# Expert jobs with the rows as stationary operand and the weights read in place

## The diff under test

The rows are now the stationary operand of the first two products, and the expert's w1 and w3 are the moving one, read from the big buffer at an offset that a register holds; the copies of the weights and the padding fall away. The product of both halves (`hid`) then has the rows on its partitions, so TensorE turns it in three pieces, together with the rows of a later job, and ScalarE takes all four pieces out of PSUM with one copy. The product with w2 for job J is issued in the step of job J + 2 instead of J + 1. AHEAD goes from 12, 6, 5, 5 to 12, 5, 4, 4. In the preparation the scaling of the rows moves from VectorE to ScalarE, 16 comparisons become 2, and 32 matmuls become 16; the places at which the preparation and the recurrence stand between the jobs shift by a job or two.

```diff
@@ -919,25 +917,25 @@
-                    'logits': 13, 'softmax': 13, 'exp': 13, 'top': 14, 'first': 15, 'second': 16, 'ranks': 17, 'weigh': 16,
-                    'scale': 17, 'slots': 18, 'spread': 19, 'number': 20, 'ids': 20, 'experts': 21}
-        ADDS_IN_LAST = (5, 6)
-        AHEAD = [ROWS, 6, 5, 5]
+                    'logits': 13, 'softmax': 14, 'exp': 14, 'top': 15, 'first': 15, 'second': 16, 'ranks': 16, 'weigh': 17,
+                    'scale': (17, 18), 'slots': 17, 'spread': 18, 'lanes': (19, 20), 'number': 20, 'ids': 21, 'experts': 21}
+        ADDS_IN_LAST = (4, 6)
+        AHEAD = [ROWS, 5, 4, 4]
...
         def gather_pool(J):
 
@@ -1162,7 +1174,7 @@
             if J == 0:
                 g.wait_ge(s_store, STORES * B)
             if J >= ROWS:
-                g.wait_ge(s_rTp, J - ROWS + 1)
+                g.wait_ge(s_tp, turns(J - ROWS))
             g.indirect_dma_start(rows[:, J % ROWS, :], None, xs_d[m],
                                  bass.IndirectOffsetOnAxis(ap=id_in[:, m % 2, s:s + 1], axis=0)).then_inc(s_row[J % ROWS], 16)
 
@@ -1195,34 +1207,67 @@
 
 
 
-        def turn_rows_tensor(J):
+
+
+        def steps(m, t):
+
+            return (JOBS + 2) * m + t + 2
+
+        def turns(J):
+
+            m, s = divmod(J, JOBS)
+            return steps(m, s - 1)
+
+        def turn_tensor_step(m, t):
             pe = nc.tensor
-            pe.wait_ge(s_row[J % ROWS], 16 * (J // ROWS + 1))
-            if J:
-                pe.wait_ge(s_rT, J)
-            pe.transpose(ps[:, BK_R, 0:P], rows[:, J % ROWS, :], ident[:, :]).then_inc(s_rTp, 1)
+            n = steps(m, t)
+            if n >= 2:
+                pe.wait_ge(s_t, n - 1)
+            if 0 <= t - 1 < JOBS:
+                J = JOBS * m + t - 1
+                pe.wait_ge(s_hid, J + 1)
+                for c in range(len(HC)):
+                    ins = pe.transpose(ps[:, BK_R, P * c:P * c + P], hid[:, J % 2, P * c:P * c + P], ident[:, :])
+            if t + 1 < JOBS:
+                J = JOBS * m + t + 1
+                pe.wait_ge(s_row[J % ROWS], 16 * (J // ROWS + 1))
+                ins = pe.transpose(ps[:, BK_R, 3 * P:4 * P], rows[:, J % ROWS, :], ident[:, :])
+            ins.then_inc(s_tp, 1)
+
+        def turn_scalar_step(m, t):
+            a = nc.scalar
+            n = steps(m, t)
+            a.wait_ge(s_tp, n)
+            if 0 <= t - 1:
+                a.wait_ge(s_AB, 2 * (JOBS * m + min(t, JOBS)))
+            if 0 <= t - 3:
+                a.wait_ge(s_yp, JOBS * m + t - 2)
+            c0, c1 = 0 if 0 <= t - 1 < JOBS else 3, 4 if t + 1 < JOBS else 3
+            a.activation(turned[:, n % 2, c0:c1, :].rearrange("p c l -> p (c l)"), ps[:, BK_R, P * c0:P * c1], ACT.Copy).then_inc(s_t, 1)
 
         def up_tensor(J):
             pe = nc.tensor
-            pe.wait_ge(s_rT, J + 1)
-            for w, (copied, bank, taken) in enumerate(((s_w1, BK_A, s_silu), (s_w3, BK_B, s_hid))):
-                pe.wait_ge(copied, J + 1)
-                if J:
-                    pe.wait_ge(taken, J)
-                for c in range(len(HC)):
-                    ins = pe.matmul(ps[:, bank, P * c:P * c + P], wj[:, J % WJS, w, P * c:P * c + P], rowsT[:, J % 2, :],
-                                    start=True, stop=True)
-                ins.then_inc(s_AB, 1)
+            m, s = divmod(J, JOBS)
+            n = steps(m, s - 1)
+            e = pe.value_load(job_expert[0:1, m % 2, s:s + 1], min_val=0, max_val=NE - 1)
+            pe.wait_ge(s_t, n)
+            if J:
+                pe.wait_ge(s_silu, J)
+            pe.matmul(ps[:, BK_A, 0:HID], turned[:, n % 2, 3, :], w13[:, bass.ds(e, 1), 0, :].squeeze(1), start=True, stop=True).then_inc(s_AB, 1)
+            if J >= 2:
+                pe.wait_ge(s_hid, J - 1)
+            pe.matmul(ps[:, BK_B + J % 2, 0:HID], turned[:, n % 2, 3, :], w13[:, bass.ds(e, 1), 1, :].squeeze(1), start=True, stop=True).then_inc(s_AB, 1)
 
         def down_tensor(J):
             pe = nc.tensor
             m, s = divmod(J, JOBS)
+            n = steps(m, s + 1)
             e = pe.value_load(job_expert[0:1, m % 2, s:s + 1], min_val=0, max_val=NE - 1)
-            pe.wait_ge(s_hid, J + 1)
+            pe.wait_ge(s_t, n)
             if J:
                 pe.wait_ge(s_y, J)
             for c, (h0, hw) in enumerate(HC):
-                ins = pe.matmul(ps[:, BK_Y, 0:P], hid[0:hw, J % 2, P * c:P * c + P], w2s[0:hw, bass.ds(e, 1), c, :].squeeze(1),
+                ins = pe.matmul(ps[:, BK_Y, 0:P], turned[0:hw, n % 2, c, :], w2s[0:hw, bass.ds(e, 1), c, :].squeeze(1),
                                 start=(c == 0), stop=(c == len(HC) - 1))
             ins.then_inc(s_yp, 1)
 
@@ -1232,16 +1277,18 @@
             if J == 0:
                 pe.wait_ge(s_ww, 16 * 5)
                 pe.wait_ge(s_A, PAIRS * GROUPS)
+                pe.wait_ge(s_E, GROUPS * GH)
             if s == 0:
                 pe.wait_ge(s_job, m + 1)
-                turn_rows_tensor(J)
-            if s + 1 < JOBS:
-                turn_rows_tensor(J + 1)
+                turn_tensor_step(m, -1)
             up_tensor(J)
-            if s:
-                down_tensor(J - 1)
+            turn_tensor_step(m, s)
+            if s >= 2:
+                down_tensor(J - 2)
             between_tensor(m, s)
             if s == JOBS - 1:
+                turn_tensor_step(m, JOBS)
+                down_tensor(J - 1)
                 down_tensor(J)
 
...
-        def take_rows_scalar(J):
-            a = nc.scalar
-            a.wait_ge(s_rTp, J + 1)
-            if J >= 2:
-                a.wait_ge(s_AB, 2 * (J - 1))
-            a.activation(rowsT[:, J % 2, :], ps[:, BK_R, 0:P], ACT.Copy).then_inc(s_rT, 1)
-
-        def gate_scalar_job(J):
+        def silu_scalar(J):
             a = nc.scalar
             a.wait_ge(s_AB, 2 * J + 1)
             if J >= 2:
                 a.wait_ge(s_hid, J - 1)
-            a.activation(silu[:, J % 2, :], ps[:, BK_A, 0:HP], ACT.Silu).then_inc(s_silu, 1)
+            a.activation(silu[:, J % 2, :], ps[:, BK_A, 0:HID], ACT.Silu).then_inc(s_silu, 1)
 
         def take_out_scalar(J):
             a = nc.scalar
@@ -1290,34 +1330,18 @@
                 a.wait_ge(s_ret[J % OUTS], 16 * (J // OUTS))
             a.activation(ysb[:, J % OUTS, :], ps[:, BK_Y, 0:P], ACT.Copy).then_inc(s_y, 1)
 
-        def take_w3_scalar(J):
-            a = nc.scalar
-            m, s = divmod(J, JOBS)
-            e = a.value_load(job_expert[0:1, m % 2, s:s + 1], min_val=0, max_val=NE - 1)
-            if J >= WJS:
-                a.wait_ge(s_AB, 2 * (J - WJS + 1))
-            a.activation(wj[:, J % WJS, 1, :], w13[:, bass.ds(e, 1), 1, :].squeeze(1), ACT.Copy).then_inc(s_w3, 1)
-
...
         def job_scalar(J):
-            a = nc.scalar
             m, s = divmod(J, JOBS)
             if s == 0:
-                if J == 0:
-                    a.wait_ge(s_ww, 16 * 5)
-                    a.wait_ge(s_pad, 1)
-                a.wait_ge(s_job, m + 1)
-                take_w3_scalar(J)
-                take_w3_scalar(J + 1)
-                take_rows_scalar(J)
-            if s + 1 < JOBS:
-                take_rows_scalar(J + 1)
-            gate_scalar_job(J)
-            if s:
-                take_out_scalar(J - 1)
-            if s + 2 < JOBS:
-                take_w3_scalar(J + 2)
+                turn_scalar_step(m, -1)
+            silu_scalar(J)
+            turn_scalar_step(m, s)
+            if s >= 2:
+                take_out_scalar(J - 2)
             between_scalar(m, s)
             if s == JOBS - 1:
+                turn_scalar_step(m, JOBS)
+                take_out_scalar(J - 1)
                 take_out_scalar(J)
 
...
-        def take_w1_vector(J):
-
+            for k in range(2):
+                if s == at["scale"][k]:
+                    scale_scalar(m + 1, k)
+            if s == at["spread"]:
+                prepare_scalar(m + 1, "high")
+
+        def mix_vector(J):
             v = nc.vector
             m, s = divmod(J, JOBS)
-            e = v.value_load(job_expert[0:1, m % 2, s:s + 1], min_val=0, max_val=NE - 1)
-            if J >= WJS:
-                v.wait_ge(s_AB, 2 * (J - WJS) + 1)
-            v.tensor_copy(wj[:, J % WJS, 0, :], w13[:, bass.ds(e, 1), 0, :].squeeze(1)).then_inc(s_w1, 1)
-
-        def mix_vector(J):
-            v = nc.vector
             v.wait_ge(s_silu, J + 1)
             v.wait_ge(s_AB, 2 * J + 2)
             if J >= 2:
-                v.wait_ge(s_yp, J - 1)
-            v.tensor_tensor(hid[:, J % 2, :], silu[:, J % 2, :], ps[:, BK_B, 0:HP], MUL).then_inc(s_hid, 1)
+                v.wait_ge(s_tp, steps(*divmod(J - 2, JOBS)) + 1)
+            v.tensor_tensor(hid[:, J % 2, 0:HID], silu[:, J % 2, :], ps[:, BK_B + J % 2, 0:HID], MUL).then_inc(s_hid, 1)
 
         def job_vector(J):
             v = nc.vector
             m, s = divmod(J, JOBS)
-            if s == 0:
-                if J == 0:
-                    v.wait_ge(s_ww, 16 * 5)
```

(121 more changed lines are left out.)

41 lines of the change are left out of this document (12 added, 29 removed).

## The program it belongs to

```python
scores = softmax(xf @ gate_w.T)                  # 2048 tokens, 8 experts
sel = top_k(scores + expert_bias, 2)             # two experts for each token
# rows sorted by expert, each scaled by its score
for e in range(8):
    h = silu(xe @ w1[e]) * (xe @ w3[e])          # 128 -> 352
    out += h @ w2[e]                             # 352 -> 128
```

## Where the time went without the edit

| what | value |
|---|---|
| median of 3 runs | 667.46 us |
| the profiled execution, its own time | 665.79 us |
| span of the profile | 664.0 us |
| granted TensorE clock, mean over the span | 0.838 |
| TensorE (PE) busy | 514.8 us, 78% |
| VectorE (DVE) busy | 392.5 us, 59% |
| ScalarE (ACT) busy | 309.3 us, 47% |
| GpSimd (POOL) busy | 307.5 us, 46% |

### One profiled run, no edit

The page is one execution under the profiler, slowest core; times in us unless marked ns, Lnnn a source line. Parts: engine busy times, 40 slices in busy tenths (PEclk is TensorE's granted clock), DMA queues, the critical chain, the costliest instruction groups (busy, mean ns, idle before and its releaser), DMA issues. The chain is left out here.

```text
span 664.0 us, 13296 instructions
## 1 busy us (share of the span) xinstructions
PE 514.8 (78%) x4369; PEld 401.5 (60%) x4385; DVE 392.5 (59%) x953; ACT 309.3 (47%) x636; POOL 307.5 (46%) x321
## 2 busy tenths in 40 slices
PE   2756887898798688788787889877769786798882
PEld 1433465565465455677776757876655785687771
DVE  4656979968969986352772536467263737434322
ACT  1553687667575465535433433542423454244440
POOL 3121464554454267255426354653451664546651
PEclk9865599679677677887877999988779989789997
DMA  5055244233299001101301210121210013122123
GB/s 132 11 130 81 65 82 92 69 61 77 71 241 203 31 16 24 63 29 39 96 17 41 84 33 15 39 70 55 96 27 14 25 40 97 33 96 73 41 43 108
DMA packets 36453, 44.13 MB, mean 66 GB/s; under 512 B 5900, under 2 KB 31012, under 8 KB 36388
## 3 DMA queue, kind: packets, MB, share of 16 engines
q1 hardware_dynamic: 30500, 31.22, 18.5%
q0 software_dynamic: 5888, 12.07, 7.4%
HBM read 26.43 MB, written 15.86 MB: 64 GB/s over the span
## 5 line engine op out<-in xcount | busy, mean ns | idle before, releaser
L1213 PE MATMUL ps<-rowsT,wj 128*128 128x128 f32 x1104 | 163.4, 300 | 31.2 <-DVE hid L1364 12.8
L1213 PEld LDWEIGHTS ps<-rowsT,wj 128*128 128x128 f32 x1104 | 149.9, 212 | 39.1 <-issue 34.6
L1174 POOL DMA_INDIRECT token_out<-ysb,id_out x92 | 93.8, 1019 | 121.5 <-ACT ysb L1291 104.5
L845 POOL TENSOR_TENSOR PP<-PP,E 128x512 f32<-128x512 f32 x64 | 84.5, 1320 | 105.9 <-ACT PP L799 105.8
L1364 DVE TENSOR_TENSOR hid<-silu,ps 128x384 f32<-128x384 f32 x92 | 50.8, 552 | 134.3 <-PE ps L1213 54.8
L1166 POOL DMA_INDIRECT tiled<-scaled_rows,id_in x92 | 92.3, 1003 | 40.2 <-issue 22.2
L799 ACT ACTIVATE PP<-A,feps 128x1024 f32<-128x1024 f32 x80 | 92.0, 1151 | 36.4 <-DVE A L762 36.1
L762 DVE TENSOR_SCALAR A<-ps 128x1024 int32<-128x1024 int32 x80 | 96.5, 1216 | 20.8 <-PE ps L669 20.4
L1225 PE MATMUL ps<-room,hid 128*128 x552 | 88.4, 300 | 11.5 <-ACT ysb L1291 9.1
L1225 PEld LDWEIGHTS ps<-room,hid 128*128 128x128 f32 x552 | 75.9, 208 | 18.6 <-issue 16.8
L1291 ACT ACTIVATE ysb<-ps 128x128 f32<-128x128 f32 x92 | 25.6, 278 | 113.0 <-PE ps L1225 71.4
(11 more groups left out here) (195 smaller groups left out, 652.5 us busy)
## 6 DMA issues: line engine op xcount, KB each, us to landing
QS<-parts SPq DMA_DIRECT2D x24, 192.0 KB
KS<-parts SPq DMA_DIRECT2D x24, 192.0 KB
parts<-room SPq DMA_DIRECT2D x32, 128.0 KB, 2.4
scaled_rows<-xT SPq DMA_DIRECT2D x8, 512.0 KB
yb<-token_out SPq DMA_DIRECT2D x8, 512.0 KB, 3.8
room<-in_L_ffn_w_dram SPq DMA_DIRECT2D x2, 1408.0 KB, 12.6
tiled<-scaled_rows,id_in POOLq DMA_INDIRECT x92
token_out<-ysb,id_out POOLq DMA_INDIRECT x92
```

Of the source, the lines that this page charges most:

```text
L845: g.tensor_tensor(w, w, E[:, hh % 4, :], MUL).then_inc(s_PD, 1)
L1174: g.indirect_dma_start(yr_d[m], bass.IndirectOffsetOnAxis(ap=id_out[:, m % 2, s:s + 1], axis=0), ysb[:, J % OUTS, :], None).then_inc(s_ret ...
L1213: ins = pe.matmul(ps[:, bank, P * c:P * c + P], wj[:, J % WJS, w, P * c:P * c + P], rowsT[:, J % 2, :], start=True, stop=True)
```

## A guess before measuring

The prediction took the rows' round trip (copy, return, gather, turn) to bound the kernel, one job to a loop after the change. Before 667, fourth group +88, third +69, borders -9: 815 us, range 750 to 865.

## Timing with the edit

Slower: a run takes 19.8% more time than it did.

The kernel after takes 800.28 us, the median of 10 runs (795.21 to 808.17); the kernel before, in 10 runs, 668.05 us. The ratio is 1.198, with a 95% interval of 1.192 to 1.203: 132 us slower. The profiled execution has a span of 791.6 us, against 664.0.

The account below looks back on a forecast made before the run.

Parts of the forecast that it names:

- The length of the loop: One job's round trip after the change: 5.4 us, turn 0.33, three down products 0.93, hand-overs 0.4, about 7.0 us.
- The fourth group: Last group of 23 jobs, four ahead: one job to a loop, 161 us for 73, +88 us.
- The third group: Jobs with four ahead, half of the other work hiding in the wait: 180 us for 111, +69 us.
- The second group: Jobs with five ahead: two jobs to a loop, 3.5 us each, so level.
- The borders: Between groups: shorter preparation cuts GpSimd's 7.80 us wait for row numbers by 3 us at three borders, -9 us.
- What held the old kernel: Last group before the change: the round trip of a job's rows holds it to 3.2 us a job.
- The strongest way to the other side: Whole kernel: gathers land early, TensorE sets about 2.8 us a job, about 645 us; faster by over 2% had 0.07.

## Looking back

### Why the prediction was right

The kernel took 800.28 us where 815 was forecast with a range of 750 to 865, and slower by over 2% where that had 0.88. The main cause is the one forecast: with the gathers only four jobs ahead and the product with w2 a job later, each gather waits for the return of the product just before it, so one job at a time goes round copy, return, gather, turn and product, 7.28 us a job in the fourth group for 3.16 before. It is shown from two sides. With the gathers six ahead, and nothing else undone, the changed kernel took 662.21 us, and TensorE did not wait for a gathered row once, where it had waited 173.9 us. With the product with w2 issued one step earlier and the gathers left at four ahead it took 717.2 us, and the waits for rows fell to 21.6 us.

Neither half does it alone. The old kernel with the change's shorter lookahead took 695.83 us, 27 us more than before; the changed kernel with the old lookahead in the third and fourth group (five ahead) took 673.65 us, 5 us more, which lies within the scatter of single runs; both together cost 132. Each half takes one job out of the loop: three, then two, then one. A job cannot take less than the time of the loop divided by the jobs in it. With three that is about 2.4 us and with two about 3.6 (estimates from the 7.28), near or below the 3.2 to 3.5 us that a job of the fourth group took with three jobs in the loop (before, and with six ahead); with one it is 7.28.

Point by point:

- **The length of the loop.** It was put at 5.4 us from the copy of a product to the turn of the row gathered behind it, and 7.0 us in all. The first part is shorter at first, 4.5 us (copy at 662.25, turn at 666.76), because the gather then lands 2.7 us after its start and not 3.6. The last seven gathers of the group take 3.6 us, and the gather from which the 5.4 us were read was the first of the last seven of its group. The second part grows when the clock falls: the product with w2 takes 0.93 us at a granted clock of 1.00 and 1.64 at 0.50. The loop that begins with the copy at 662.25 measured 6.34 us, and a later one 7.98 (copies at 740.27 and 748.25); 7.28 is the mean, near the estimate.
- **The fourth group.** +88 us was forecast, +78.6 measured. A job took a little longer than forecast, but not all 23 pass the loop one by one: at the end no gathers are left, and the last three copies follow 3.8, 1.6 and 1.5 us after the one before (772.13 to 779.01).
- **The third group.** +69 us was forecast, +65.9 measured: 175.8 us where 180 was forecast. It was forecast that half of the other work in this group, the recurrence above all, hides in the wait. An estimate from the paces of the fourth group: 23 jobs take 73 of the 109.9 us before and 167 of the 175.8 after, so of 37 us of other work some 8 still show, and more than half hid.
- **The second group.** With five ahead it was forecast level; it became 6.0 us longer, 112.3 for 106.3, and with six ahead it is 108.2.
- **The borders.** -9 us was forecast for the shorter preparation, 3 us less of GpSimd's wait for row numbers at each of three borders. The kernel before has that wait at two borders only (7.80 and 7.93 us); after the change it is gone from both, because the gathers there wait for products. The gain lies elsewhere: the stretch up to the first group and the first group are together 23 us shorter in the two profiles. Of the 9.5 us ahead of the first group part is scatter: over the profiles the first turn lies at 257.7 to 265.1 us with the new job and at 263.0 to 268.4 with the old one. The gain of the first group is steady (79.0 to 83.0 us with the new job, 92.7 to 95.7 with the old one). There, with 12 ahead, the changed job itself is quicker: from the ninth to the twentieth copy a job takes 3.09 us (297.79 to 331.75) for 3.53 (312.61 to 351.48). That gain was not in the sum.
- **What held the old kernel.** The prediction began with the statement that the round trip of the rows held a job to 3.2 us before the change. This step was wrong. With eight ahead the old kernel took 678.51 us, 1.016 of its time, and though TensorE then waited for no rows at all, the copies of products in the middle of the fourth group still came in pairs, one pair every 6.4 us, 3.2 us a job (from 630.57 to 636.97 as from 614.67 to 621.07 before). In each pair one copy is 3.0 to 3.1 us late, with eight ahead as before, and the trace names no source. The waits for rows in the old trace (4.6 us from 560 us on) were short, and the prediction read the pace from one of them. Part of the loss goes with another wait: GpSimd waits 35.2 us for row numbers at two borders of groups, where it waited 15.7. The forecast did not suffer, because the loop after the change was summed from its own parts, but the forecast for the old kernel with four ahead, taken from three times 3.2 us, came out 39 us too high.
- **The strongest way to the other side**, gathers that land early and a time of about 645 us, did not come about with four ahead. Even where rows no longer bind, the changed kernel stays above 645: 662 us with six ahead, 668 with eight.

In the loop the rows are turned 2.7 us after their gather's start, and 0.98 of these are GpSimd's instruction. The Trainium skill (DMA: Bandwidth & Descriptors, section "Anatomy of one DMA — SWDGE (gpsimd) path") puts about 2 us of fixed cost on every such transfer, whatever its size. The trace agrees in kind for these gathers; the 3.6 us of the last seven, of the same size, are not in it.

What stays open is the wait that is left when rows no longer bind: with six and with eight ahead ScalarE gets the turned rows some 2.4 us late every few jobs, and in the old kernel its copy of a product comes some 3 us late every second job. In one such wait with eight ahead the gather of the rows had begun 13.7 us before their copy, so it is not their way; the source is in none of the traces.

### What to carry to other kernels

When one engine issues a result's store and then the load of a later item, store and load are one loop: count how many items pass in it, and divide the whole round trip by that number: an item cannot take less. Moving a result one step later and shortening a lookahead by one each take an item out; look at both together, because the second one to leave can cost several times the first. An engine seen waiting for a transfer once is no proof that the transfer sets the pace. A run with more lookahead tells, but by the waits and the pace in its trace and not by its time alone: looking further ahead can cost time elsewhere, as at the borders here.

### What the runs showed of the hardware

- Where TensorE waits in every loop its granted clock is lower, and the lower clock lengthens the loop. In the fourth group of the changed kernel the clock is 0.67 for 0.90 before; with five ahead, where the same 324 matmuls run with one wait for rows from 560 us on, it is 0.91. In the loop that begins at 662.25 us the clock is 1.00 (2.4 GHz) from the turn to the copy of the product, and the product with w2 takes 0.93 us. In the next loop it is 0.50 (1.2 GHz) there, the product takes 1.64 us, and the loop 7.04 us for 6.34. The engine was idle for the same time ahead of both turns (1.46 and 1.45 us), so one wait by itself does not tell the level:

```profile
core 0: us, PE busy (x) PEld busy (x) DVE busy (x) ACT busy (x) POOL busy (x), PEclk, DMA share, GB/s
666.70:668.60 1.90, 1.26 (x7) 0.89 (x7) 0.00 (x0) 0.61 (x2) 0.00 (x0) 1.00 0.00 0
673.00:675.70 2.70, 2.23 (x8) 1.94 (x9) 0.00 (x0) 0.67 (x2) 0.00 (x0) 0.50 0.00 0
```

  The Trainium skill (TensorE: Matmul & The Clock Gate, section "HAM oscillation — how this bites in real kernels") describes a kernel in which the waits for transfers let the clock fall again and again. The trace agrees in kind, with 0.67 against 0.90.
- Gathers of the same size land at two distances. In the chain of waits of the kernel after, of the last stretch, they take 2.9 us or less up to the one at 711.60, and 3.6 us from the one at 718.88 to the last:

```profile
711.60 2.89 DMA tiled<-scaled_rows,id_in
718.88 3.56 DMA tiled<-scaled_rows,id_in
...
765.99 3.57 DMA tiled<-scaled_rows,id_in
```

  The last jobs of a group have unused places, and all of them read the same last row of the scaled rows (the minimum taken in the stage that makes the row numbers). Whether that is the cause was not tried.
